# A convolution on 64x64 array tiles, and pixel spectra on two column tiles

### What is the reference?

```python
# x: 16 x 64 x 128 x 128 float32, group norm over 32 groups of two channels
# layer 0
n0 = gn(x)
conv = conv2d(n0, w[..., None] repeated to 3x3, padding 1) + conv_b
low  = real(ifft2(einsum(fft2(n0)[..., :16, :16], fft2(kernel)[..., :16, :16])))
x = x + low + conv + bias
# layer 1: tiles of 8x8 with a border, 10x10 windows
n1 = gn(x)
X = transform2d(windows(n1))            # 256 windows of 100 pixels, 64 channels
Y = einsum('blixy,oixy->bloxy', X, weight)   # complex, per frequency
x = x + crop(inverse2d(Y), 8x8)
```

### What was edited?

The convolution works on both halves of the image at once. For each of 8 steps, the even output rows of both halves share one bank (upper half on PSUM partitions 0 to 63, lower half on 64 to 127) and the odd ones another. Each parity has, for each half, one matmul of 128 rows and 64 columns of the array and one of 64 rows and 64 columns, and the half-precision ones have 64 columns each. One VectorE add of 128 partitions takes a bank. The transform of the next image's rows moves to every second step, uses two banks instead of four, and its transposes go to other banks. The coefficients use four other banks in turn.

The spectra of a pixel tile are made by four matmuls of 64 array columns and 50 streamed columns (two halves, two parts) in place of one of 128 and 100; real parts land on PSUM partitions 0 to 63 and imaginary ones on 64 to 127, and copies of 128 partitions take them out.

```diff
--- before.py
+++ after.py
@@ -23,6 +23,7 @@
 GCHUNK = 4
 GCHUNKS = -(-BLOCKS // GCHUNK)
 CONV_FILLS = ROWPAIRS // 4
+CONV_STEPS = CONV_FILLS // 2
 PAIRS = TILES * TILES // 2
 GRP = 2
 T1_FILLS = PAIRS // GRP // 4
@@ -250,7 +251,7 @@
         T2_ALL, IN_ALL = GRP * T2_FILLS, GRP * IN_FILLS
         XH_CHUNKS = C // 4
         BANDS = [M_TILE + 1, 3 * M_TILE + 1, 5 * M_TILE + 1, HALF]
-        FT_BANKS = [2, 3, 0, 1, 2, 3, 2, 3]
+        FT_BANKS = [0, 1, 2, 3, 0, 1, 2, 3]
         LAST = TRIPS - 1
 
         def upto(it, u, per_image, k=0):
@@ -511,20 +512,18 @@
                 for n in range(0, 8, 2):
                     dve.wait_ge(ft_full, upto(it, u, 8, n + 1))
                     dve.tensor_copy(ft[:, :, 8 * n:8 * n + 8],
-                                    ps[FT_BANKS[n]][:, :].bitcast(f16).rearrange("p (o h) -> p h o", h=H)
+                                    wide[FT_BANKS[n]].bitcast(f16).rearrange("p (o h) -> p h o", h=H)
                                     ).then_inc(ft_even, 1)
 
             def convolved(it, u):
 
                 for n in range(CONV_FILLS):
-                    h, j = n % 2, n // 2
+                    j, par = n // 2, n % 2
                     dve.wait_ge(conv_full, upto(it, u, CONV_FILLS, n + 1))
-                    for par in range(2):
-                        dst = xr[u][C * h:C * h + C, 8 * j + par:8 * j + 8:2, :]
-                        ins = dve.tensor_tensor(dst, ps[n % 2][C * par:C * par + C, :].rearrange("p (r w) -> p r w", w=W),
-                                                dst, ALU.add)
-                    ins.then_inc(conv_done, 1)
-                    if h == 0 and j:
+                    dst = xr[u][:, 8 * j + par:8 * j + 8:2, :]
+                    dve.tensor_tensor(dst, ps[2 * (j % 2) + par][:, :].rearrange("p (r w) -> p r w", w=W), dst,
+                                      ALU.add).then_inc(conv_done, 1)
+                    if par == 0 and j:
 
                         dve.wait_ge(conv_done, upto(it, u, CONV_FILLS, n))
                         rowstats(xr[u], 2 * j - 2)
@@ -568,11 +567,10 @@
                     dve.wait_ge(px_used, upto(it, u, T1_ALL, 2 * (k + 1)))
                     if n == 0 and grp > 0:
                         dve.wait_ge(fq_full, upto(it, u, FQ_ALL, grp * FQ_FILLS))
-                    for h in ((1,) if n % 2 else (0, 1)):
-                        src = pw[n % 2][C * h:C * h + C, :, 0:4 * PX].rearrange("p b (t v f) -> p v f b t", v=2, f=SLOTS)
-                        for v in range(2):
-                            dst = spec[C * v:C * v + C, :, 64 * h + 8 * n:64 * h + 8 * n + 8].rearrange("p f (b t) -> p f b t", b=2)
-                            ins = dve.tensor_copy(dst, src[:, v])
+                    h = n % 2
+                    src = pw[n % 2][:, h:2, 0:8 * SLOTS].rearrange("p h (t f) -> p h f t", f=SLOTS)
+                    dst = spec.rearrange("p f (h t) -> p h f t", h=2)[:, h:2, :, 8 * n:8 * n + 8]
+                    ins = dve.tensor_copy(dst, src)
                     ins.then_inc(fw_odd_upper if n % 2 else fw_even, 1)
                     if more and grp and n == 0:
                         variance(it, u + 1, 0)
@@ -675,20 +673,19 @@
 
                 def out(q):
                     act.wait_ge(xh_read, upto(it, u, XH_CHUNKS, 4 * (q + 1)))
-                    act.copy(a_t[:, q, :], wide[q]).then_inc(a_done, 1)
+                    act.copy(a_t[:, q, :], wide[q % 2]).then_inc(a_done, 1)
 
                 def transposed_out(q):
                     act.wait_ge(b_full, upto(it, u, 4, q + 1))
 
                     dst = b_t[:, :, 16 * q:16 * q + 16].rearrange("p k (g cc) -> p cc g k", cc=4)
-                    src = ps[2 + q % 2][:, :].rearrange("p (cc g k) -> p cc g k", cc=4, g=4)
+                    src = wide[2 + q % 2].rearrange("p (cc g k) -> p cc g k", cc=4, g=4)
                     act.copy(dst, src).then_inc(b_done, 1)
 
+                out(0)
                 for q in range(3):
-                    out(q)
-                for q in range(3):
+                    out(q + 1)
                     transposed_out(q)
-                out(3)
                 transposed_out(3)
 
             def spectrum(it, u):
@@ -735,7 +732,7 @@
                 for n in range(1, 8, 2):
                     act.wait_ge(ft_full, upto(it, u, 8, n + 1))
                     act.copy(ft[:, :, 8 * n:8 * n + 8],
-                             ps[FT_BANKS[n]][:, :].bitcast(f16).rearrange("p (o h) -> p h o", h=H)).then_inc(ft_odd, 1)
+                             wide[FT_BANKS[n]].bitcast(f16).rearrange("p (o h) -> p h o", h=H)).then_inc(ft_odd, 1)
 
             def pixels_and_spectra(it, u, grp, more):
                 for n in range(T1_FILLS + 1):
@@ -749,20 +746,15 @@
                             act.wait_ge(px_used, upto(it, u, T1_ALL, k - 1))
                         act.copy(px[n % 2][0:PX, :], ps[2 + n % 2][0:PX, :]).then_inc(t1_done, 1)
 
-                    if n < 4:
+                    if n < 4 or n % 4:
                         continue
-                    m = (n // 4) * 2 - 1
+                    m = n // 2 - 1
                     k = grp * FW_FILLS + m
-                    if n % 4 == 0:
-                        act.wait_ge(px_used, upto(it, u, T1_ALL, 2 * (k + 1)))
-                        if m == 1 and grp > 0:
-                            act.wait_ge(fq_full, upto(it, u, FQ_ALL, grp * FQ_FILLS))
-                    for v in (range(2) if n == T1_FILLS else range(n % 4, n % 4 + 1) if n % 4 < 2 else ()):
-                        src = pw[1][0:C, :, 0:4 * PX].rearrange("p b (t v f) -> p v f b t", v=2, f=SLOTS)
-                        dst = spec[C * v:C * v + C, :, 8 * m:8 * m + 8].rearrange("p f (b t) -> p f b t", b=2)
-                        ins = act.copy(dst, src[:, v])
-                        if v == 1:
-                            ins.then_inc(fw_odd_lower, 1)
+                    act.wait_ge(px_used, upto(it, u, T1_ALL, 2 * (k + 1)))
+                    if m == 1 and grp > 0:
+                        act.wait_ge(fq_full, upto(it, u, FQ_ALL, grp * FQ_FILLS))
+                    src = pw[1][:, 0, 0:8 * SLOTS].rearrange("p (t f) -> p f t", f=SLOTS)
+                    act.copy(spec[:, :, 8 * m:8 * m + 8], src).then_inc(fw_odd_lower, 1)
 
             def products(it, u, grp):
                 for n in range(FQ_FILLS):
@@ -843,7 +835,9 @@
 
                 q, gq = n // 4, n % 4
                 pe.wait_ge(xh_in[n % 4], upto(it, u, 16 * XH_CHUNKS // 4, 16 * (n // 4 + 1)))
-                pe.matmul(wide[q][32 * gq:32 * gq + 32, :], dft[:, :], xh[n % 4][:, :, :].rearrange("p c w -> p (c w)"),
+                if q >= 2 and gq == 0:
+                    pe.wait_ge(a_done, upto(it, u, 4, q - 1))
+                pe.matmul(wide[q % 2][32 * gq:32 * gq + 32, :], dft[:, :], xh[n % 4][:, :, :].rearrange("p c w -> p (c w)"),
                           start=True, stop=True).then_inc(xh_read, 1)
 
             def rows_dft_transposed(it, u, quarters):
@@ -853,7 +847,7 @@
                     if q >= 2:
                         pe.wait_ge(b_done, upto(it, u, 4, q - 1))
                     for cc in range(4):
-                        ins = pe.transpose(ps[2 + q % 2][:, P * cc:P * cc + P], a_t[:, q, P * cc:P * cc + P], ident[:, :])
+                        ins = pe.transpose(wide[2 + q % 2][:, P * cc:P * cc + P], a_t[:, q, P * cc:P * cc + P], ident[:, :])
                     ins.then_inc(b_full, 1)
 
             def columns_dft(it, u, part):
@@ -898,7 +892,7 @@
 
                         held = max(m for m in range(n) if FT_BANKS[m] == FT_BANKS[n])
                         pe.wait_ge(ft_odd if n % 2 else ft_even, upto(it, u, 4, held // 2 + 1))
-                    bank = ps[FT_BANKS[n]][:, :].bitcast(f16)
+                    bank = wide[FT_BANKS[n]].bitcast(f16)
                     for j in range(8):
                         ins = pe.transpose(bank[:, P * j:P * j + P], g16[:, 8 * n + j, :, :].rearrange("p v k -> p (v k)"),
                                            ident16[:, :])
@@ -908,29 +902,43 @@
 
 
                 pe.wait_ge(g_used, upto(it, u, GCHUNKS, GCHUNKS))
-                between = {2: range(0, 4), 6: range(4, 8), 10: range(8, 12), 14: range(12, 16)}
-                quarters = {11: range(0, 1), 12: range(1, 2), 13: range(2, 3), 15: range(3, 4)}
-                for n in range(CONV_FILLS):
-                    h, j = n % 2, n // 2
-                    r = 32 * h + 4 * j
-                    if n >= 2:
-                        pe.wait_ge(conv_done, upto(it, u, CONV_FILLS, n - 1))
-                    bank = ps[n % 2]
-                    pe.matmul(bank[:, :], w0[:, :], s[:, r:r + 4, :].rearrange("p r w -> p (r w)"), start=True, stop=False)
-                    pe.matmul(bank[:, :], w1[:, :], s[:, r + 1:r + 5, :].rearrange("p r w -> p (r w)"), start=False, stop=False)
-                    if n == 0:
+                after = {1: 0, 3: 1, 5: 2, 7: 3}
+                for j in range(CONV_STEPS):
```

(49 more changed lines are left out.)

### What did one profiled run look like?

How to read it: one execution, slowest core, us unless ns; L and a number is a source line. 1 busy time by engine, 2 the same in 40 slices (tenths; PEclk the granted TensorE clock), 3 DMA queues, 4 the chain that set the end, 5 groups by cost and what they waited for, 6 DMA issues and landing times.

```text
span 3013.1 us, 63593 instructions
## 1 busy us (share of the span) xinstructions
PE 2572.1 (85%) x22592; PEld 2069.3 (69%) x22592; DVE 2160.2 (72%) x3741; ACT 1299.1 (43%) x2177; POOL 1038.0 (34%) x1542
## 2 busy tenths in 40 slices
PE   3498997989988899798988989799897989989887
PEld 1377685876858678485876858668585776858676
DVE  2577776777767767687777777677786777777765
ACT  1145352453626345263452535435263452535434
POOL 4417143171512516134171432616224171432610
PEclk9799998999989989899898999999998899999998
DMA  7040603315051330603315051240603306051202
GB/s 226 23 90 9 161 2 104 67 41 128 5 143 24 82 88 9 162 2 96 74 31 140 2 133 37 65 106 6 164 2 87 83 9 161 2 133 30 57 1 57
DMA packets 145215, 213.94 MB, mean 71 GB/s; under 512 B 6500, under 2 KB 138212, under 8 KB 138468
## 3 DMA queue, kind: packets, MB, share of 16 engines
q1 hardware_dynamic: 137728, 134.24, 18.8%
q0 software_dynamic: 5408, 73.67, 9.9%
q10 hardware_dynamic: 1732, 1.54, 0.2%
HBM read 142.31 MB, written 67.11 MB: 70 GB/s over the span
## 4 chain that ended last, share of the span: by engine, by line
PE 66%; DVE 11%; issue 9%; POOL 8%; DMA 3%; ACT 3%; DVEq 0%; POOLq 0%; ACTq 0%; SPq 0%
PE pw L961 14%; PE pw L975 12%; PE ps L948 7%; PE ps L919 7%; PE ps L920 6%; PE ps L1022 5%; POOL g L377 5%; PE pw L846 3%; DVE u L587 2%; DMA xh<-in_x_dram 2%; DVE s_x L575 2%; PE ps L903 2%; PE pw L889 2%; PE ps L1001 2%; POOL carry L271 2%
## 5 line engine op out<-in xcount | busy, mean ns | idle before, releaser
L271 POOL TENSOR_TENSOR carry<-carry 16x1 f32<-16x1 f32 x624 | 210.7, 338 | 1663.0 <-DVE sm L474 888.5
L961 PE MATMUL pw<-fwd,px 128*128 128x100 f32 x4096 | 549.5, 280 | 12.2 <-DVE s_x L575 7.1
L575 DVE COPY s_x<-pw 64x400 f32<-64x400 f32 x768 | 440.0, 573 | 143.0 <-PE pw L961 134.8
L961 PEld LDWEIGHTS pw<-fwd,px 128*128 128x128 f32 x4096 | 513.7, 197 | 25.1 <-ACT px L750 12.5
L524 DVE TENSOR_TENSOR xr<-ps,xr 64x512 f32<-64x512 f32 x512 | 352.6, 689 | 155.4 <-PE ps L925 150.1
L377 POOL TENSOR_SCALAR g<-xr,sm 64x512 f32<-64x512 f32 (+2 forms) x544 | 437.8, 805 | 22.9
L975 PE MATMUL pw<-wf,s_x 128*128 128x128 f32 x3200 | 409.2, 285 | 29.8 <-DVE s_x L575 29.8
L750 ACT COPY px<-ps 100x512 f32<-100x512 f32 x512 | 298.4, 586 | 280.7 <-PE ps L948 278.0
L975 PEld LDWEIGHTS pw<-wf,s_x 128*128 128x128 f32 x3200 | 383.8, 198 | 32.4 <-ACT s_x L763 28.3
L948 PE MATMUL ps<-ident,s_x 128*100 128x128 f32 x2048 | 322.7, 286 | 52.4 <-DVE s_x L556 52.4
L780 ACT COPY u<-pw 128x512 f32<-128x512 f32 (+1 forms) x416 | 235.5, 570 | 257.2 <-PE pw L975 257.2
(11 more groups left out here) (78 smaller groups left out, 2737.0 us busy)
## 6 DMA issues: line engine op xcount, KB each, us to landing
xr<-in_x_dram SPq DMA_DIRECT2D x32, 2048.0 KB, 19.5
out_dram<-xr POOLq DMA_DIRECT2D x64, 1024.0 KB, 12.6
xh<-in_x_dram SPq DMA_DIRECT2D x192, 256.0 KB, 3.5
u<-in_x_dram SPq DMA_DIRECT2D x64, 256.0 KB, 4.0
wf<-in_p_w_dram POOLq DMA_DIRECT2D x1, 3200.0 KB, 12.8
u<-in_q_w_dram POOLq DMA_DIRECT2D x1, 3200.0 KB, 20.0
rows<-in_c_rows_dram ACTq DMA_DIRECT2D x1, 512.0 KB
taps<-in_c_taps_dram ACTq DMA_DIRECT2D x1, 384.0 KB
```

Of the source, the lines that this page charges most:

```text
L575: ins = dve.tensor_copy(dst, src[:, v])
L961: ins = pe.matmul(pw[(m // 2) % 2][:, m % 2, PX * j:PX * j + PX], px[m % 2][:, P * j:P * j + P], fwd[:, :], start=True, stop=True)
```

### How long did it take before?

| what | value |
|---|---|
| median of 3 runs | 3019.52 us (3014.94 to 3023.0) |
| profiled execution | 3014.87 us, span 3013.1 us |
| TensorE matmuls busy | 2572.1 us (85%), 22592 instructions |
| TensorE weight loads busy | 2069.3 us (69%) |
| VectorE busy | 2160.2 us (72%), 3741 instructions |
| ScalarE busy | 1299.1 us (43%) |
| GpSimd busy | 1038.0 us (34%) |
| chain that ended last | TensorE 66%, VectorE 11%, issue 9%, GpSimd 8% |
| mean granted TensorE clock | 0.931 |

### What did the forecast say?

The prediction took TensorE to bound both changed stages. Its terms, -87 (convolution), -48 (stalls), +110 (spectra round trips) and +20 (later row transform), summed to -5 us, so near 3012 us, range 2900 to 3140.

### Did it help?

Slower: a run takes 1.2% more time than it did.

The changed kernel takes 3052.56 us (median of 4 runs, 3048.12 to 3064.6) against 3020.78 us for the one before: a ratio of 1.0115, with a 95% interval of 1.0082 to 1.0147. It is slower by about 32 us. The ratios and intervals in this document are estimated over the runs, so they differ a little from the quotient of two medians.

What follows compares the result with a forecast made beforehand.

Steps and rivals of the forecast that it cites:

- Some of that should hide, as each tile has short records; I count 110 us.: Spectra: of 143 us for 512 round trips between full array and column tiles, part hides behind short records, leaving 110 us.
- The term for the spectra: Spectra fills alternating with full-array transposes: 512 round trips of 0.28 us, 143 us, counted as 110 us lost.
- The price of a round trip: Rows DFT: 0.13 us going into column tiles and 0.15 us more for the next full-array pair, about 0.28 us.
- 0.87 us per fill should stay: Spectra: columns streamed and weights loaded per column tile are unchanged, so a fill itself keeps its 0.87 us.
- The rival named in the prediction: Spectra: small matmuls overlap only partly, a fill grows 0.5 us, about 3160 us; slower overall had chance 0.44.
- The tail of the convolution: After the convolution: the next image's row transform ends later behind it, costing about 20 us.
- TensorE bounds both stages: Spectra and convolution: VectorE idles 143.0 us before copies and 155.4 us before adds, nearly all waiting for TensorE.
- a lighter VectorE is worth little by itself: Spectra and convolution: halving VectorE's copies and adds (440.0 and 352.6 us busy) buys little by itself.
- The convolution step: Convolution: if four 64x64 tiles overlap, 3.98 us for two fills becomes 3.30 us, saving 87 us over 128 steps.
- 48 us for stalls "late in the convolution and at the start of the products": Convolution's end and products' start: a lighter VectorE removes stalls of an estimated 3 us an image, 48 us in all.

### Why was the prediction wrong?

The prediction was 3012 us, a gain of a few microseconds at nearly even chances, in a range of 2900 to 3140. The kernel takes 3052.56 us against 3020.78. (The terms of the prediction add up to -5 us, which from 3019.52 us gives 3014.5 and not 3012; this slip decides nothing.)

**Main cause.** The pixel spectra were moved to column tiles, but between any two fills (a fill is the spectra of four window pairs) stand transposes that use the full array, and TensorE pays for each change of tiling. A spectrum fill with its transposes went from 1.31 to 1.65 us. About 0.28 us of that is the round trip between full array and column tiles: taking transposes and fills two by two, which about halves the changes and leaves every matmul as it is, brought two fills from 3.30 to 3.02 us and the kernel from 3052.56 to 2994.06. In the old kernel, a single 2-column matmul on a column tile ahead of each fill took it to 3179.40 us, and the same matmul on the full array to 3049.74, from 3021.56. With the new spectra alone the kernel took 3126.51 us, with the new convolution alone 2948.47, against 3024.26: the spectra lost, the convolution gained.

**The step that failed: "Some of that should hide, as each tile has short records; I count 110 us."** The term for the spectra was 110 us and measured 141: the two spectra stages grew by 4.87 + 3.94 = 8.81 us an image, times 16. The price of a round trip had been read rightly, 0.28 us from the row transform's column tiles, and 512 of them were put at 143 us. Then a discount was taken with no row behind it. The runs show the price of each round trip paid in full. Transposes and spectra grew on both sides of each change, from 0.44 to 0.57 and from 0.87 to 1.07 us. In the kernel before, the first load of weights ran 0.11 us ahead of its matmul; after, the two start together, so nothing is loaded ahead across a change. How much of the 0.28 us comes from that no run separates. The Trainium skill, in "TensorEngine Tiling (Array Packing)", section Key Properties, says that changing the tiling mode drains TensorE; the trace agrees in that no load runs ahead there, and the page gives no price.

**A smaller miss of the same term: "0.87 us per fill should stay".** Of two fills next to each other, with no change between them, the second took 0.93 us in the kernel with pairs, so the tiles cost about 0.06 us a fill more than the full array even when left alone. The rival named in the prediction, tiles that overlap only partly so that a fill grows by 0.5 us, did not come.

**Luck in the size.** That the full price of 143 us comes so near the measured 141 is partly chance. There are 480 round trips and not 512, as two fills stand together at the end of each group: 480 x 0.28 = 134 us. The slower fills add 512 x 0.06 = 31. Against that, a wait of 0.81 us an image for VectorE's copies in the second spectra stage is gone, 13 us in 16 images. This gives 152 us; the other 11 are open.

**The tail of the convolution: counted as 20 us, measured 35.** The last quarter of the next image's row transform now comes after the last convolution step, and its column transform waits for that and for two ScalarE copies: 3.74 us instead of 1.57, 2.17 x 16 = 35 us.

**What was right.** TensorE bounds both stages, and a lighter VectorE is worth little by itself: its copies and adds in them lost 419 us of busy time and its waits for TensorE grew. The convolution step was forecast at 3.30 us and takes 3.31, so four 64x64 tiles do overlap: eight 512-column records in 1.02 us, where two on the full array took 0.86. The whole stage fell from 40.06 to 34.10 us, 95 us in 16 images where 87 were counted.

**What came out by luck: 48 us for stalls "late in the convolution and at the start of the products".** The stages beside the convolution and the spectra gave 44 us, but only in part for that reason. The wait for VectorE ahead of the products fell by 1.10 us an image, 18 us. Late in the convolution there was nothing to win, as the page of the kernel before shows: TensorE was idle for 0.2 us in the whole kernel (the last number) ahead of the first matmuls of the convolution's fills, where a wait for VectorE's adds would stand.

```profile
L919 PE MATMUL ps<-s_x,w 128*128 128x512 f32 x512 | 281.2, 631 | 0.2
```

The rest came from what the prediction had not named: the products, which no longer meet a fallen clock (0.89 us an image, 14 us; see the last section), and the coefficients (0.77 us, 12 us).

**The sum with measured terms:** -95 - 44 + 141 + 35 = +37 us, beside 32 between the medians and 38 between the two traces.

### What carries over to other kernels?

Array tiles pay where many matmuls of the same tiling follow each other, as in this convolution (3.98 to 3.31 us a step with two changes in it); where they alternate with full-array work, count one round trip (0.2 to 0.3 us here) for each alternation, in full, and set it against what a short burst lasts (0.4 to 0.9 us here). If the alternation must stay, batch it: pairs of fills brought 58 us here for two more buffers. Batching is not free of the other engines: the same pairs with the old spectra and their 64-partition copies took 3031.83 us, 83 more than without pairs, as VectorE's gathers came late. The fastest kernel tried here leaves the spectra as they were and takes the new convolution alone, 2948.47 us. When a cost has been read from a row, a discount on it needs a row too.

### What did the runs show of the hardware that was not expected?

A wait of TensorE of under two microseconds was followed, in many images, by half the granted clock. In the kernel before, TensorE waits 1.86 us for VectorE's last spectrum copies ahead of the 100 products, and in 9 of 16 images the products and what follows to the next transposes then took 12.9 to 13.0 us instead of 11.4. The timeline row of one such image, and its stretches with the granted clock (busy us and counts of TensorE, its weight loads, VectorE, ScalarE and GpSimd, then the clock, the share of the DMA engines and GB/s):

```profile
570.83 13.06 PE L975 MATMUL pw<-wf,s_x 128*128 128x128 f32 x100 [1.86 <-DVE s_x L575]
```

```profile
566.00:570.80 4.80, 2.98 (x26) 2.76 (x25) 4.08 (x9) 2.04 (x4) 0.00 (x0) 1.00 0.02 3
570.80:573.00 2.20, 2.17 (x10) 2.17 (x11) 2.20 (x4) 0.01 (x1) 0.00 (x0) 0.52 0.00 0
573.00:576.00 3.00, 3.00 (x23) 3.00 (x23) 3.00 (x6) 1.73 (x3) 0.00 (x0) 0.78 0.00 0
576.00:580.00 4.00, 4.00 (x38) 4.00 (x37) 4.00 (x8) 2.46 (x6) 0.00 (x0) 1.00 0.00 0
```

The clock was 1.00 in the stretch with the idle time and 0.52 when the products began, which is the lower of its two levels (1.2 of 2.4 GHz) for nearly all of that stretch. From 576 us on it was 1.00 again. The same stage in the kernel after:

```profile
579.10:581.00 1.90, 1.81 (x16) 1.82 (x17) 1.90 (x4) 0.55 (x1) 0.00 (x0) 1.00 0.00 0
581.00:584.00 3.00, 3.00 (x30) 3.00 (x29) 3.00 (x6) 1.85 (x5) 0.00 (x0) 1.00 0.00 0
```

After the change the wait is 0.76 us and no image has the fall. In the other kernels tried, a wait of 1.37 us (a 2-column matmul on a column tile ahead of each fill) was followed by a fall in 3 of 16 images, one of 1.79 us (the same on the full array) in 3, one of 1.86 us (the new convolution alone) in 11, and one of 2.39 us (old spectra in pairs with the new convolution) in all 16. So 1.1 us less of waiting was worth 0.89 us more an image than itself. Longer waits went with more falls, but the length does not settle it: seven images of the kernel before waited 1.86 us and kept the clock. What else decides was not tried.
